# Transformer block with routed experts: normalisation on ScalarE, another order of loads, low parts on GpSimd

### What does this kernel compute?

```python
xn = (x - mean(x)) / sqrt(var(x) + 1e-5)              # by row

qkv = xn @ w_qkv.T + b_qkv                            # 16 heads of 16
attn = softmax(q @ k.T / 4) @ v ;  attn = attn @ w_o.T + b_o

scores = softmax(xn @ gate_w.T)                       # 64 experts
topk_w, topk_ids = top_k(scores, 6) ;  topk_w /= sum(topk_w) + 1e-20
g, u = split(xn @ w_gate_up[e].T)                     # 176 each
routed = sum over the 6 experts of topk_w * ((silu(g) * u) @ w_down[e].T)
sg, su = split(xn @ ws_gate_up.T)                     # shared expert, 352 each
shared = (silu(sg) * su) @ ws_down.T

out = x + attn + routed + shared
```

### Which lines change?

ScalarE normalises the rows as scale times x plus shift, with a shift that VectorE makes for four tiles at once. The three other x groups are loaded ahead of the projections' weights, whose arrival has a semaphore apart from that of the router's weights. VectorE makes the low part of the router's weights alone; GpSimd makes that of the projections' weights, ahead of its memsets of V and K. TensorE waits for the former ahead of the router and for the latter ahead of the first projection. The shared expert's weights are split ahead of the selection. One fill part of four writes moves from before the first move of q and k to after the second.

```diff
     def _(sp):
         sp.dma_start(base[:, 0:4, :], x_v[:, 0:4, :]).then_inc(x_in[0], 16)
-        sp.dma_start(raw[:, O_GATE:O_QKV]..., gate).then_inc(wq_in, 16)
-        sp.dma_start(raw[:, O_QKV:O_SGU]..., wqkv).then_inc(wq_in, 16)
+        sp.dma_start(raw[:, O_GATE:O_QKV]..., gate).then_inc(gate_in, 16)
         for g in range(1, 4):
             sp.dma_start(base[:, 4 * g:4 * g + 4, :], x_v[:, 4 * g:4 * g + 4, :]).then_inc(x_in[g], 16)
+        sp.dma_start(raw[:, O_QKV:O_SGU]..., wqkv).then_inc(wqkv_in, 16)
...
-        for i in range(5):
+        for i in range(4):
             fill_part(i)
         qk_move(0)
-        for i in range(5, 11):
+        for i in range(4, 10):
             fill_part(i)
         qk_move(1)
-        for i in range(11, FILLS):
+        for i in range(10, FILLS):
             fill_part(i)
...
         link(pool.memset(aS[:, :, FS:SC * SH], 0.0))
+        pool.wait_ge(wsh_ok, 2)
+        pool.tensor_tensor(WSL[:, O_QKV:O_SGU], raw[:, O_QKV:O_SGU], raw32(WSH[:, O_QKV:O_SGU]), ALU.subtract)\
+            .then_inc(wsl_ok, 1)
         pool.wait_ge(xn_ok, TILES)
...
-        pe.wait_ge(wsl_ok, 1)
+        pe.wait_ge(gate_lo, 1)
         router(0)
...
         logits(3)
+        pe.wait_ge(wsl_ok, 1)
         project("q", 0)
...
+        def normalise(g):
+            sc.wait_ge(shift_ok, g + 1)
+            for t in range(4 * g, 4 * g + 4):
+                nc.scalar.activation(XE[:, t, 0:D], base[:, t, :], ACT.Identity, bias=rstd[:, t, 3:4],
+                                     scale=rstd[:, t, 2:3]).then_inc(xn_ok, 1)
+
         square_root(0)
-
-        sc.wait_ge(wq_in, 32)
-        nc.scalar.activation(WSH[:, O_GATE:O_SGU], raw[:, O_GATE:O_SGU], ACT.Copy).then_inc(wsh_ok, 1)
+        sc.wait_ge(gate_in, 16)
+        nc.scalar.activation(WSH[:, O_GATE:O_QKV], raw[:, O_GATE:O_QKV], ACT.Copy).then_inc(wsh_ok, 1)
+        normalise(0)
         square_root(1)
         xt_high(0)
         xt_high(1)
+        normalise(1)
         square_root(2)
         xt_high(2)
         xt_high(3)
+        normalise(2)
+        sc.wait_ge(wqkv_in, 16)
+        nc.scalar.activation(WSH[:, O_QKV:O_SGU], raw[:, O_QKV:O_SGU], ACT.Copy).then_inc(wsh_ok, 1)
         square_root(3)
+        normalise(3)
...
-        logits(0)
         sc.wait_ge(w_in0, 32)
         nc.scalar.activation(WSH[:, O_SGU:O_SD], raw[:, O_SGU:O_SD], ACT.Copy).then_inc(wsh_ok, 1)
+        logits(0)
         logits_t(2)
+        nc.scalar.activation(WSH[0:SH, O_SD:O_WO], raw[0:SH, O_SD:O_WO], ACT.Copy).then_inc(wsh_ok, 1)
         logits_t(3)
-        nc.scalar.activation(WSH[0:SH, O_SD:O_WO], raw[0:SH, O_SD:O_WO], ACT.Copy).then_inc(wsh_ok, 1)
         logits(1)
...
-        def normalise(g):
+        def shift(g):
             ve.wait_ge(sqrt_ok, g + 1)
             link(nc.vector.reciprocal(rstd[:, 4 * g:4 * g + 4, 2], rstd[:, 4 * g:4 * g + 4, 1]))
-            for t in range(4 * g, 4 * g + 4):
-                nc.vector.tensor_scalar(XE[:, t, 0:D], base[:, t, :], mv[:, t, 0:1], rstd[:, t, 2:3],
-                                        ALU.subtract, ALU.mult).then_inc(xn_ok, 1)
+            nc.vector.scalar_tensor_tensor(out=rstd[:, 4 * g:4 * g + 4, 3], in0=mv[:, 4 * g:4 * g + 4, 0],
+                                           scalar=-1.0, in1=rstd[:, 4 * g:4 * g + 4, 2],
+                                           op0=ALU.mult, op1=ALU.mult).then_inc(shift_ok, 1)
...
         stats(0)
-        normalise(0)
+        shift(0)
         stats(1)
+        shift(1)
         ve.wait_ge(wsh_ok, 1)
-        low(WSL[:, O_GATE:O_SGU], raw[:, O_GATE:O_SGU], WSH[:, O_GATE:O_SGU]).then_inc(wsl_ok, 1)
-        normalise(1)
+        low(WSL[:, O_GATE:O_QKV], raw[:, O_GATE:O_QKV], WSH[:, O_GATE:O_QKV]).then_inc(gate_lo, 1)
         stats(2)
         xt_low(0)
         xt_low(1)
-        normalise(2)
+        shift(2)
         stats(3)
         xt_low(2)
         xt_low(3)
-        normalise(3)
+        shift(3)
...
+        ve.wait_ge(wsh_ok, 3)
+        low(WSL[:, O_SGU:O_SD], raw[:, O_SGU:O_SD], WSH[:, O_SGU:O_SD])
+        ve.wait_ge(wsh_ok, 4)
+        low(WSL[0:SH, O_SD:O_WO], raw[0:SH, O_SD:O_WO], WSH[0:SH, O_SD:O_WO]).then_inc(wsl2_ok, 1)
         largest(0)
-        ve.wait_ge(wsh_ok, 2)
-        low(WSL[:, O_SGU:O_SD], raw[:, O_SGU:O_SD], WSH[:, O_SGU:O_SD])
-        ve.wait_ge(wsh_ok, 3)
-        low(WSL[0:SH, O_SD:O_WO], raw[0:SH, O_SD:O_WO], WSH[0:SH, O_SD:O_WO]).then_inc(wsl2_ok, 1)
```

More of the change, by code:

```diff
@@ L106, in block_kernel @@
     st6 = sb("st6", [P, TILES, 6], f32)
-    rstd = sb("rstd", [P, TILES, 3], f32)
+    rstd = sb("rstd", [P, TILES, 4], f32)
     posi = sb("posi", [P, TILES * K], i32)
@@ L209, in block_kernel @@
     x_in = [sem(f"x_in{g}") for g in range(4)]
-    wq_in, w_in0, wo_in, b_in = sem("wqkv_in"), sem("weights_in"), sem("wo_in"), sem("bias_in")
+    gate_in, wqkv_in, w_in0, wo_in, b_in = sem("gate_in"), sem("wqkv_in"), sem("weights_in"), sem("wo_in"), sem("bias_in")
     bv_set = sem("bias_rows_zeroed")
@@ L213, in block_kernel @@
     const_ok = sem("const_ok")
-    var_ok, sqrt_ok, xn_ok = sem("var_ok"), sem("sqrt_ok"), sem("xn_ok")
+    var_ok, sqrt_ok, shift_ok, xn_ok = sem("var_ok"), sem("sqrt_ok"), sem("shift_ok"), sem("xn_ok")
+    gate_lo = sem("gate_lo_ok")
     chain = sem("vector_chain")
@@ L389, in _ @@
         sp.dma_start(base[:, 0:4, :], x_v[:, 0:4, :]).then_inc(x_in[0], 16)
-        sp.dma_start(raw[:, O_GATE:O_QKV].rearrange("p (c n) -> p c n", c=DC), gate).then_inc(wq_in, 16)
-        sp.dma_start(raw[:, O_QKV:O_SGU].rearrange("p (c n) -> p c n", c=DC), wqkv).then_inc(wq_in, 16)
+        sp.dma_start(raw[:, O_GATE:O_QKV].rearrange("p (c n) -> p c n", c=DC), gate).then_inc(gate_in, 16)
         for g in range(1, 4):
             sp.dma_start(base[:, 4 * g:4 * g + 4, :], x_v[:, 4 * g:4 * g + 4, :]).then_inc(x_in[g], 16)
+        sp.dma_start(raw[:, O_QKV:O_SGU].rearrange("p (c n) -> p c n", c=DC), wqkv).then_inc(wqkv_in, 16)
         sp.dma_start(raw[:, O_SGU:O_SD].rearrange("p (c n) -> p c n", c=DC), wsgu).then_inc(w_in0, 16)
```

### What does the profiler show before the change?

One profiled execution on the slowest core, in us unless ns is written; L12 is line 12 of the kernel. 1 busy time (PEld: TensorE's weight loads), 2 busy tenths in 40 slices (PEclk: granted clock), 3 DMA queues, 4 the chain that ended last, 5 costly groups with the idle time before them and its releaser, 6 DMA issues.

```text
span 593.1 us, 12407 instructions
## 1 busy us (share of the span) xinstructions
PE 506.0 (85%) x3930; PEld 436.1 (74%) x3930; DVE 459.6 (77%) x1215; ACT 381.7 (64%) x875; POOL 378.1 (64%) x315
## 2 busy tenths in 40 slices
PE   1786888887999999997899999999999999999700
PEld 1476777764676666665689999999999999999600
DVE  5876878875667766784599999999999999999500
ACT  2355212336566766667588888988888898888500
POOL 2279834645677776773047777777777777776660
PEclk9998988999899999999999999999999999999955
DMA  7969996018666966956269999999999999999347
GB/s 270 337 151 285 289 338 229 1 60 194 143 166 162 220 167 169 220 176 217 83 155 257 241 244 236 241 245 243 241 249 258 232 242 249 245 252 231 41 46 141
DMA packets 80372, 121.08 MB, mean 204 GB/s; under 512 B 15101, under 2 KB 45758, under 8 KB 80052
## 3 DMA queue, kind: packets, MB, share of 16 engines
q1 hardware_dynamic: 56996, 92.19, 54.3%
q0 software_dynamic: 23312, 28.10, 25.0%
HBM read 58.99 MB, written 54.79 MB: 192 GB/s over the span
## 4 chain that ended last, share of the span: by engine, by line
DMA 48%; PE 17%; DVE 11%; POOL 8%; issue 7%; ACT 4%; SPq 3%; DVEq 0%; POOLq 0%; ACTq 0%
DMA out<-y,ids 21%; DMA sums<-y,ids 21%; POOL slot_rows L612 4%; PE bank L678 4%; PE bank L680 3%; PE bank L679 3%; DVE mx L1601 2%; DMA QS<-mTs 2%; SPq L437 2%; PE bank L765 2%; POOL base L547 2%; DMA base<-x 1%; ACT full L1159 1%; DVE aS L1579 1%; DMA QS<-qhi 1%
## 5 line engine op out<-in xcount | busy, mean ns | idle before, releaser
L640 POOL DMA_INDIRECT out<-y,ids x64 | 103.7, 1620 | 65.9 <-DMA out<-base 30.3
L640 POOL DMA_INDIRECT sums<-y,ids x64 | 102.4, 1600 | 29.1 <-issue 20.3
L612 POOL DMA_INDIRECT slot_rows<-XE,posi x96 | 93.1, 970 | 33.7 <-issue 33.6
L1601 DVE TENSOR_REDUCE mx<-bank 128x2 f32<-128x512 f32 x128 | 84.7, 689 | 36.0 <-PE bank L749 28.4
L1224 ACT ACTIVATE EX<-bank 128x512 f32<-128x512 f32 x128 | 72.2, 600 | 35.7 <-PE bank L765 33.6
L678 PE MATMUL bank<-GH,xTH 128*128 128x352 f32 x256 | 93.6, 366 | 0.7 <-ACT EX L1224 0.7
L680 PE MATMUL bank<-GH,xTL 128*128 128x352 f32 x256 | 83.0, 324 | 0.0
L679 PE MATMUL bank<-GL,xTH 128*128 128x352 f32 x256 | 82.6, 323 | 0.0
L1378 DVE TENSOR_TENSOR GL<-raw,GH 128x704 fp32r<-128x704 f32 x64 | 57.1, 892 | 10.5 <-ACT GH L1246 8.7
L1250 ACT ACTIVATE sg<-bank 128x176 f32<-128x176 f32 x128 | 40.1, 315 | 24.4 <-PE bank L680 23.4
L1280 ACT ACTIVATE y<-bank,wcol 128x256 f32<-128x256 f32 x128 | 52.2, 459 | 5.2 <-PE bank L983 3.5
(11 more groups left out here) (171 smaller groups left out, 1496.6 us busy)
## 6 DMA issues: line engine op xcount, KB each, us to landing
raw<-wgu SPq DMA_DIRECT2D x64, 352.0 KB
slot_rows<-fill SPq DMA_DIRECT2D x64, 272.0 KB, 8.5
xin<-slot_rows SPq DMA_DIRECT2D x64, 272.0 KB
raw<-wd SPq DMA_DIRECT2D x64, 112.0 KB
QS<-qhi SPq DMA_DIRECT2D x32, 128.0 KB
KS<-khi SPq DMA_DIRECT2D x32, 128.0 KB, 5.3
raw<-wd SPq DMA_DIRECT2D x64, 64.0 KB
sums<-fill SPq DMA_DIRECT2D x9, 256.0 KB, 6.2
```

What stands on the lines that cost most here:

```text
L612: pool.indirect_dma_start(xs_d, bass.IndirectOffsetOnAxis(ap=posi[:, i:i + 1], axis=0), XE[:, i // K, :], None).then_inc(scat_in, 16)
L640: pool.indirect_dma_start(sums[n], bass.IndirectOffsetOnAxis(ap=ids[:, c % BODY, j:j + 1], axis=0), y[:, c % 4, j, :], None, bounds_check= ...
L1601: nc.vector.tensor_reduce(mx[:, b % 2, :, h], s_bank(n)[:, :] .rearrange("p (j n) -> p j n", j=2), AX.X, ALU.max, negate=True)\
```

### How fast was the old version?

| | before |
|---|---|
| time, median of 3 runs | 594.67 us (587.36 to 596.52) |
| profiled execution, own time | 594.71 us |
| profiled execution, span | 593.1 us |
| TensorE matmul busy | 506.0 us, 85% |
| VectorE busy | 459.6 us, 77% |
| ScalarE busy | 381.7 us, 64% |
| GpSimd busy | 378.1 us, 64% |
| mean granted clock of TensorE | 0.958 |

### Did it help?

The edit cost 0.74% of the run time.

The kernel became a little slower: 597.22 us median of 22 runs (593.86 to 602.23) against 594.03 us for the kernel before (22 runs, 587.23 to 602.33), a ratio of 1.0074, 95% interval 1.0049 to 1.0099, so 2.9 to 5.9 us. Forecast were 4.3 us less.

What follows compares the result with a forecast made beforehand. Up to about 45 us a serial chain from x landing through VectorE and TensorE to the projections was taken to set the end. Starting projections 4.3 us earlier gave 594.7 - 4.3 = about 590.4 us, range 583.5 to 596.5.

Steps and rivals of the forecast that it cites:

- the second x group lands near 7 us instead of 10.77: Start of the kernel: the second x load, no longer behind the projection weights, should by bytes land near 7 us.
- GpSimd's subtraction takes 5 to 7 us and ends just ahead of need: Before the projections: GpSimd's 128x1536 subtraction, priced from an addition of 0.8 us, runs from about 18 to 24.5 us.
- The strongest way to a slower time: GpSimd's subtraction takes three times as long, projections wait until 38 us, time about 603 us; slower by over 2%: 0.03.
- the last group is normalised at about 20 us and the projections start near 28.4: Opening chain: last normalisation at about 20 us instead of 25.4; after the remaining copies projections start 4.3 us earlier.
- ScalarE's normalisation: Opening chain: ScalarE takes over four normalisations, 1.7 us for a group of four, in series with its copies.
- GpSimd's memsets and additions end near 39.5 us: Behind GpSimd's subtraction: they end near 39.5 us instead of 40.7, still before the top values at about 40.2.
- the earlier split of the shared weights costs little and the fills have slack: Shared low parts ahead of the selection cost the first selection little, as nothing waits for that half alone; fills have slack.
- GpSimd's step behind the largest values: GpSimd's step at 44.64 us was to move as much as the rest.
- the whole gain carries through: Projections to the end: all 4.3 us reach the final time, as fills have slack and the later order is the same.
- the experts keep one pace: From 300 us on, the experts were to keep their own pace and simply begin earlier or later.

### Why was the prediction wrong?

The main cause: GpSimd's new subtraction of the projections' weights holds VectorE until it ends, just when VectorE needs 0.17 us for the last normalisation shift. The shift took 3.27 us, TensorE stood idle for 5.25 us and went on at a granted clock of 0.50, and the projections began at 34.73 us instead of 32.70; the kernel took 1.0074 (1.0049 to 1.0099) of its time before. With VectorE making that low part itself the shift took 0.17 us, the projections began at 33.31 us and the ratio was 1.0030 (0.9997 to 1.0063); with a GpSimd subtraction added to that kernel whose result nobody needs there, the shift took 2.58 us, the projections began at 34.65 us and the ratio was 1.0061 (1.0019 to 1.0103). The cause is shown at the projections' start, where it makes 1.42 of the 2.03 us that were lost; the other 0.61 us hangs on a wait for the last bias, which came to light without the hold: with the biases loaded right behind x as well the projections began at 31.34 us, 1.36 ahead of the kernel before. The intervals of the whole times overlap, so they agree with this but would not show it alone.

Point by point:

- That the second x group lands near 7 us instead of 10.77: right in the changed kernel, where its statistics began at 7.49 us without a wait. In the six other kernels that load in this order VectorE waited for it and began at 7.84 to 8.52 us.
- That GpSimd's subtraction takes 5 to 7 us and ends just ahead of need: the step that failed. It was priced by its own length, which was even shorter (3.44 us, from 19.13 to 22.57), and by who waits for its result; what it does to the engine beside it was put at nothing, and was 3.1 us on a shift of 0.17. The strongest way to a slower time that was named, a subtraction three times as long, was another mechanism and did not happen. The trace of the kernel before had the sign in it: VectorE's timeline shows a conversion of 128x96 values of 2.00 us, which began with a GpSimd subtraction of 1.94 us (at 44.64 us) and ended with it; another conversion in that kernel, of 128x64 values, took 0.20 us.

```profile
44.65 2.00 DVE L1617 CAST XE<-idx 128x96 f32<-128x96 uint32 x1
46.56 0.51 DVE L1579 TENSOR_TENSOR aS<-sgS,bank 128x352 f32<-128x352 f32 x1
```

  The Trainium skill, "SBUF — State Buffer", section "Who interferes with whom", says that a VectorE instruction with two SBUF inputs contends with a GpSimd instruction that reads SBUF, that one in a two-port mode, which a cast can enter, contends with GpSimd too, and that whichever issues first holds the shared pair of ports for its whole instruction. This case agrees: with the subtraction cut into six instructions the shift took 0.57 us and ended with about the first piece, of 0.69.
- That the last group is normalised at about 20 us and the projections start near 28.4: wrong by 4.7 us (24.71) and 6.3. With VectorE making the low part, so that nothing holds its shift, 1.42 us of the 6.3 came back; the last normalisation itself gained 2.5, but ScalarE then stood 1.23 us for the last bias. With the biases loaded right behind x another 1.97 came back (31.34 us), and with TensorE kept busy through the gap by matmuls that nobody reads 0.82 (30.52 us). So the sum also left out that bias, on which ScalarE stood 0.49 us already in the kernel before, and TensorE's half pace behind an idle stretch. In that last kernel the last normalisation ended at 22.62 us, 2.6 late, and 7.9 us lay between it and the projections where 8.4 were reckoned. About 1 us of the 2.6 is the second x group, whose statistics began 1.03 us later there than in the changed kernel; ScalarE's normalisation, 2.07 us for a group where 1.7 was reckoned, is the likeliest rest, but was not tested by itself.
- That GpSimd's memsets and additions end near 39.5 us: right in the number (39.83 us) and off the chain, but by luck. The subtraction ended at 22.57 instead of 24.5 us, and the memsets then waited 2.19 us for the late last normalisation.
- That the earlier split of the shared weights costs little and the fills have slack: not contradicted. With the moved fills and the earlier split undone the ratio was 1.0136 (1.0080 to 1.0191), so they are not what was lost; the projections began 1.25 us later still, 0.72 us of it ahead of anything that this touches. GpSimd's step behind the largest values moved as much as the projections, as forecast, but back, by 1.97 us.
- That the whole gain carries through: not borne out. The kernel with the low part on VectorE, the biases early and TensorE kept busy starts its projections 2.18 us earlier than the kernel before, and its ratio was 0.9985 (0.9952 to 1.0018). Its profile has lost the head start by 140 us, after a stretch from 124 to 136 us with the granted clock at 0.59 where the kernel before had 1.00. Nor do the experts keep one pace: from the fetching of their rows to the end the eight kernels profiled took 314.1 to 320.0 us, more spread than the gain that was sought.

What stays open: a loss of 2.03 us at the projections became 3.44 us at the fetching of the experts' rows in the profile, and 2.9 to 5.9 us in the times; and the kernel with the subtraction in pieces starts its projections with the kernel before (32.72 against 32.70 us) and yet measured 1.0048 (1.0013 to 1.0082). The stretches at the lower clock between 100 and 160 us lie differently from profile to profile (from 120 to 140 us the mean granted clock was 1.00 in four of the eight kernels profiled, 0.83 in one and 0.74 in three) and are a likely reason, but one profile for each kernel can't show how often they fall where.

### What carries over to other kernels?

Before work is given to GpSimd, list what VectorE runs in the same microseconds: a GpSimd operation that reads SBUF costs not only its own time but can hold a VectorE instruction, even one of 4 values in each partition, until it ends, and a small one on the chain is the dearest. A VectorE instruction that is far longer than its shape, and ends with a GpSimd one, is the sign to look for in the profile; cutting the GpSimd operation bounds the hold; moving it into a gap of VectorE was not tried. When a chain is shortened, look for short waits in the other engines' rows, such as 0.49 us for a bias: they become the next limit, and a TensorE left idle on the way costs some of the rest in clock.

### What did the runs show of the hardware?

- The hold goes by the GpSimd instruction: beside one subtraction of 3.44 us VectorE's 0.17 us shift took 3.27, beside six pieces of 0.69 us it took 0.57, while GpSimd lost 0.7 us in sum.
- Not every pair of instructions holds. In the changed kernel a VectorE subtraction of 128x1408 values with two SBUF inputs, wholly beside GpSimd's memsets (26.14 to 33.46 us), took 1.62 us, at the pace of the 1.75 us for 128x1536 that VectorE needed with GpSimd idle. Eight searches for the largest values, with one input each, took 1.10 us beside GpSimd's additions, which read SBUF, and 1.11 in the kernel before beside memsets.

VectorE's rows and GpSimd's rows of that stretch:

```profile
30.72 1.62 DVE L1394 TENSOR_TENSOR WSL<-raw,WSH 128x1408 fp32r<-128x1408 f32 x1
...
35.00 1.10 DVE L1470 MAX8 top<-L 128x8 f32<-128x64 f32 x8
```

```profile
26.14 7.32 POOL L545 MEMSET KS<- 32x2048 f32 x4 [0.15 <-POOL V L541]
33.54 6.29 POOL L551 TENSOR_TENSOR base<-base,bo 128x256 f32<-128x256 f32 x8
```

- TensorE, idle for 2.67 us with one short burst of 0.46 us behind it, ran its next router matmuls at 0.43 us apiece; with twelve idle-time matmuls in that gap they ran at 0.23. The pace says more than the clock column: in the changed kernel the first router matmuls, from 14.66 us on, also came every 0.43 us, although the window from 15 to 18 us gives 1.00.
- A lead at the start of 2.18 us did not show in the time (0.9985, 0.9952 to 1.0018).
